# First stage of a linear-attention layer: six tiles by column halves of each weight, x on two queues ahead of the weights

**Profile.** The page is one execution under the profiler, slowest core; times in us unless marked ns, Lnnn a source line. Parts: engine busy times, 40 slices in busy tenths (PEclk is TensorE's granted clock), DMA queues, the critical chain, the costliest instruction groups (busy, mean ns, idle before and its releaser), DMA issues.

```text
span 973.5 us, 13552 instructions; the slowest of 8 cores (970.9 to 973.5 us)
## 1 busy us (share of the span) xinstructions
PE 946.2 (97%) x4912; PEld 433.6 (45%) x4912; DVE 485.0 (50%) x729; ACT 325.5 (33%) x450; POOL 17.2 (2%) x29
## 2 busy tenths in 40 slices
PE   2999999999999999999999999999999999999998
PEld 1444444444444444444444444444444444444443
DVE  4545556755468317714741671365157317614731
ACT  2254443444354107303510730274045107304510
POOL 3010000000010000000000000000000000000000
DMA  9859944434364130022012102700320130022011
GB/s 189 170 108 203 202 108 116 101 98 99 98 101 74 44 108 23 1 87 87 1 44 87 44 1 87 156 18 1 108 65 1 44 108 22 1 86 87 1 44 65
DMA packets 40337, 75.14 MB, mean 77 GB/s; under 512 B 19408, under 2 KB 19408, under 8 KB 40272
## 3 DMA queue, kind: packets, MB, share of 16 engines
q1 hardware_dynamic: 31312, 54.32, 18.4%
q0 software_dynamic: 8528, 18.88, 12.3%
q10 hardware_dynamic: 432, 1.08, 0.5%
HBM read 72.17 MB, written 16.78 MB: 91 GB/s over the span
## 4 chain that ended last, share of the span: by engine, by line
PE 95%; DMA 2%; DVE 1%; ACT 1%; issue 1%; ACTq 0%; DVEq 0%
PE p L835 23%; PE p L660 22%; PE p L800 22%; PE p L772 11%; PE p L824 11%; DMA s_wq<-x 2%; PE p L791 1%; PE p L813 1%; PE p L678 1%; PE p L650 1%; PE p L692 1%; ACT s_msk L406 0%; ACT s_msk L408 0%; DVE s_st L466 0%; ACT s_xnt L333 0%
## 5 line engine op out<-in xcount | busy, mean ns | idle before, releaser
L660 PE MATMUL p<-s_kvw,s_xnt 128*128 128x512 bf16 x1024 | 230.3, 382 | 5.5 <-ACT s_xnt L333 5.5
L800 PE MATMUL p<-s_xnt,s_win 128*128 128x512 bf16 x1024 | 231.4, 379 | 0.4 <-ACT s_wo L445 0.4
L835 PE MATMUL p<-s_kvw,s_msk 128*128 128x512 bf16 x1024 | 226.4, 379 | 0.0
L598 DVE TENSOR_TENSOR s_x<-p,s_x 128x1024 f32<-128x1024 f32 x31 | 38.0, 1224 | 244.4 <-PE p L835 244.4
L800 PEld LDWEIGHTS p<-s_xnt,s_win 128*128 128x128 bf16 x1024 | 100.1, 98 | 121.2 <-issue 0.8
L835 PEld LDWEIGHTS p<-s_kvw,s_msk 128*128 128x128 bf16 x1024 | 100.2, 98 | 120.8
L660 PEld LDWEIGHTS p<-s_kvw,s_xnt 128*128 128x128 bf16 x1024 | 99.4, 98 | 122.5 <-issue 9.4
L398 ACT ACTIVATE s_phi<-p,s_bcol 128x512 bf16<-128x512 f32 x64 | 43.8, 684 | 319.6 <-PE p L772 319.6
L824 PE MATMUL p<-s_wo,s_phi 128*128 128x512 bf16 x512 | 115.9, 379 | 0.0
L772 PE MATMUL p<-s_xnt,s_wq 128*128 128x512 bf16 x512 | 114.6, 379 | 0.0
L415 ACT ACTIVATE s_msk<-p,s_bcol 128x512 bf16<-128x512 f32 (+1 forms) x64 | 44.1, 689 | 103.5 <-DVE s_xn L573 102.0
(11 more groups left out here) (80 smaller groups left out, 478.9 us busy)
## 6 DMA issues: line engine op xcount, KB each, us to landing
s_x<-x SPq DMA_DIRECT2D x60, 512.0 KB, 4.0
y<-s_x SPq DMA_DIRECT2D x31, 512.0 KB, 2.8
s_wo<-wot POOLq DMA_DIRECT2D x2, 2048.0 KB, 21.0
s_win<-wint POOLq DMA_DIRECT2D x1, 4096.0 KB, 66.9
s_kvw<-woutt POOLq DMA_DIRECT2D x1, 4096.0 KB, 30.1
s_kvw<-wkt POOLq DMA_DIRECT2D x8, 256.0 KB, 18.9
s_kvw<-wvt POOLq DMA_DIRECT2D x8, 256.0 KB, 29.8
s_wq<-wqt POOLq DMA_DIRECT2D x1, 2048.0 KB, 37.3
```

The costliest lines, as they stand in the source:

```text
L660: i = T.matmul(pp[slot][:, 512 * half:512 * (half + 1)], s_xnt[g][:, 512 * c + 128 * q:512 * c + 128 * (q + 1)], s_w[:, 1024 * c + 512 * h ...
L800: i = T.matmul(pp[slot][:, 512 * ab:512 * (ab + 1)], s_win[:, 2048 * c + c0:2048 * c + c0 + 128], s_xnt[g][:, 512 * c:512 * (c + 1)], star ...
L835: i = T.matmul(pp[slot][:, 512 * half:512 * (half + 1)], s_msk[:, 512 * n + 128 * i_:512 * n + 128 * (i_ + 1)], s_wout[:, 1024 * n + 512 * ...
```

**Timings so far.**

| | before |
|---|---|
| median of 3 runs | 974.73 us (973.4 to 1004.05) |
| profiled execution, time | 974.59 us |
| its span on the slowest core | 973.5 us (cores 970.9 to 973.5) |
| TensorE busy | 946.2 us, 97% |
| VectorE / ScalarE / GpSimd busy | 50% / 33% / 2% |
| granted TensorE clock, every core | 1.0 |
| TensorE busy in 0 to 20 us / 20 to 30 us | 2.02 us / 7.94 us |
| mean busy share of the DMA engines, 8 to 40 us | 1.04 to 1.07 |

**Computes.**

```python
xn = layernorm(x)                                  # x: 16 x 2048 x 1024, f32
q, k, v = (heads16(xn @ W.T + b) for W, b in ((Wq, bq), (Wk, bk), (Wv, bv)))
q, k = (where(t > 0, t + 1, exp(t)) for t in (q, k))
kv = einsum('bhnd,bhnm->bhdm', k, v)               # per sequence and head
o = einsum('bhnd,bhdm->bhnm', q, kv) / max(einsum('bhnd,bhd->bhn', q, k.sum(2)), 1e-6)
attn = merge(o) @ Wo.T + bo
logits = xn @ W_in.T + b_in                        # 8 trees of 255 nodes, depth 7
path = nodes passed from the root, right where the node's logit > 0
ffn = (silu(logits) * path) @ W_out.T
y = x + attn + ffn
```

**Patch.** NF goes from 4 to 6, and each of the six tiles takes one bank at a time, for half of the columns. The order on TensorE becomes: the left column half of Wk for six tiles, in which each new tile is transposed, catches up on the chunks already used and then shares the next chunk; the right half of Wk; the two halves of Wv. Each weight is loaded as 16 transfers of 512 columns, left halves first, and only after tile 0 of x is in. Every one of the six x tiles is loaded as two column halves, on SyncE's and on ScalarE's queue. The load of the bias of K waits for a chunk of Wk, the tables and the bias of V follow the next x tiles, and these wait for chunks of the weights too. VectorE takes statistics and scaling of each tile in turn, where it had taken the next tile's statistics between them. The buffers of the six tiles lie in storage that is used later for other things. The diff, cut:

```diff
-NF = 4
+NF = 6
...
-    f_x = [s_wq[:, 2048 * i:2048 * (i + 1)].bitcast(F32) for i in range(NF)]
+    f_x = [s_xnt[4 + i // 2][:, 2048 * (i % 2):2048 * (i % 2 + 1)].bitcast(F32) for i in range(NF)]
     f_kf = [s_win[:, 2048 * i:2048 * (i + 1)].bitcast(F32) for i in range(NF)]
-    f_phik = [s_win[:, 8192 + 1024 * i:8192 + 1024 * (i + 1)] for i in range(NF)]
-    f_xn = [s_win[:, 12288 + 1024 * i:12288 + 1024 * (i + 1)] for i in range(NF)]
+    f_xn = [s_xnt[7][:, 1024 * i:1024 * (i + 1)] for i in range(4)]
+    f_xn += [s_win[:, 12288 + 1024 * i:12288 + 1024 * (i + 1)] for i in range(2)]
+    f_e = [s_win[:, 14336 + 1024 * i:14336 + 1024 * (i + 1)] for i in range(2)]
+    f_phik = [s_wq[:, 1024 * i:1024 * (i + 1)] for i in range(NF)]
     f_v = [s_wo[:, 1056 * i:1056 * (i + 1)] for i in range(NF)]
-    f_e = [s_wo[:, 4224 + 1024 * i:4224 + 1024 * (i + 1)] for i in range(2)]
...
-    d_wk = [sem(f"d_wk{c}") for c in range(8)]
-    d_wv = [sem(f"d_wv{c}") for c in range(8)]
+    d_wk = [[sem(f"d_wk{h}{c}") for c in range(8)] for h in range(2)]
+    d_wv = [[sem(f"d_wv{h}{c}") for c in range(8)] for h in range(2)]
...
+    def both(t, half=1):
+
+        return NF * half + t + 1 if t < NF else NF + t + 1
...
-        for t in (0, 2):
-            Y.dma_start(out=f_x[t], in_=x_d[128 * t:128 * (t + 1), :]).then_inc(d_xf[t], 16)
+        for t in range(NF):
+            Y.dma_start(out=f_x[t][:, 0:512], in_=x_d[128 * t:128 * (t + 1), 0:512]).then_inc(
+                d_xf[t], 16)
+        Y.wait_ge(d_wk[0][5], 16)
         Y.dma_start(out=s_bk1, in_=bass.AP(tensor=bk_d.tensor, offset=bk_d.offset,
                                            ap=[[0, 128], [1, D]])).then_inc(d_bk, 16)
+
+        def load_x(s):
+            t = s % NT
+            Y.dma_start(out=s_x[buf_x(s)], in_=x_d[128 * t:128 * (t + 1), :]).then_inc(
+                d_x[buf_x(s)], 16)
+
+        Y.wait_ge(d_wk[1][7], 16)
+        load_x(NF)
+        Y.wait_ge(d_wv[0][3], 16)
+        load_x(NF + 1)
+        Y.wait_ge(d_wv[0][7], 16)
+        load_x(NF + 2)
+        Y.dma_start(out=s_path, in_=path_d).then_inc(d_cst, 16)
+        Y.dma_start(out=s_thr, in_=thr_d).then_inc(d_cst, 16)
+        Y.dma_start(out=s_bcol, in_=bcol_d).then_inc(d_cst, 16)
         for a in range(2):
             Y.dma_start(out=s_bv[64 * a:64 * a + 64, :],
                         in_=bass.AP(tensor=bv_d.tensor, offset=bv_d.offset + 512 * a,
                                     ap=[[0, 64], [1, 512]])).then_inc(d_bv, 16)
-
-        def load_x(s):
-            t = s % NT
-            Y.dma_start(out=s_x[buf_x(s)], in_=x_d[128 * t:128 * (t + 1), :]).then_inc(
-                d_x[buf_x(s)], 16)
-
-        Y.wait_ge(d_wk[7], 16)
-        for s in range(NF, NF + 3):
-            load_x(s)
-        Y.dma_start(out=s_path, in_=path_d).then_inc(d_cst, 16)
-        Y.dma_start(out=s_thr, in_=thr_d).then_inc(d_cst, 16)
-        Y.dma_start(out=s_bcol, in_=bcol_d).then_inc(d_cst, 16)
         for t in range(NF, NT):
             Y.wait_ge(v_xn, t + 1)
             if t >= TPB:
@@ -283,10 +293,14 @@
 
     def prog_pool():
         G = nc.gpsimd
+
+        G.wait_ge(d_xf[0], 32)
...
-                G.dma_start(out=s_w[:, 1024 * c:1024 * (c + 1)],
-                            in_=w_d[128 * c:128 * (c + 1), :]).then_inc(ds[c], 16)
+            for half in range(2):
+                for c in range(8):
+                    G.dma_start(out=s_w[:, 1024 * c + 512 * half:1024 * c + 512 * (half + 1)],
+                                in_=w_d[128 * c:128 * (c + 1), 512 * half:512 * (half + 1)]).then_inc(
+                                    ds[half][c], 16)
 
...
         S = nc.scalar
         S.dma_start(out=s_ident, in_=ident_d).then_inc(d_ident, 16)
-        for t in (1, 3):
-            S.dma_start(out=f_x[t], in_=x_d[128 * t:128 * (t + 1), :]).then_inc(d_xf[t], 16)
+        for t in range(NF):
+            S.dma_start(out=f_x[t][:, 512:1024], in_=x_d[128 * t:128 * (t + 1), 512:1024]).then_inc(
+                d_xf[t], 16)
         S.preload_act_table_set(SET_LN)
         S.wait_ge(v_cns, 1)
...
+
+        def copy_v_half(t, half):
+            S.wait_ge(t_v, both(t, half))
+            S.copy(heads(v_of(t))[:, 8 * half:8 * half + 8, 0:64],
+                   bank(t).rearrange("p (h j) -> p h j", h=8)).then_inc(a_v, 1)
...
         for t in range(NF):
             rstd(t)
-        for t in range(NF):
-            copy_xt(t, 2 * t)
+            copy_xt(t, t)
         for t in range(NF):
             exp_k(t)
+        for t in range(NF):
+            copy_v_half(t, 0)
         for t in (NF, NF + 1):
             rstd(t)
-        for t in range(NF):
-            copy_v(t, t)
-            if t == 1:
-                copy_xt(NF, 0)
+        copy_xt(NF, 6)
+        for t in range(NF):
+            copy_v_half(t, 1)
...
-                V.wait_ge(d_xf[t], 16)
+                V.wait_ge(d_xf[t], 32)
...
+        def add_bk_half(t, half):
+            c = slice(512 * half, 512 * (half + 1))
+            V.wait_ge(t_k, both(t, half))
+            V.tensor_tensor(kf_of(t)[:, c], bank(t), s_bk1[:, c], ALU.add).then_inc(v_kf, 1)
...
-        ln_stats(0)
-        for t in range(1, NF):
+        for t in range(NF):
             ln_stats(t)
-            ln_apply(t - 1)
-        ln_apply(NF - 1)
+            ln_apply(t)
         V.wait_ge(d_bk, 16)
         V.tensor_scalar(s_bk1, s_bk1, 1.0, None, ALU.add).then_inc(v_bk1, 1)
         V.wait_ge(v_bk1, 1)
         for t in range(NF):
-            add_bk(t, t)
+            add_bk_half(t, 0)
+        for t in range(NF):
+            add_bk_half(t, 1)
             if t > 0:
                 max_k(t - 1)
         max_k(NF - 1)
         for t in (NF, NF + 1):
             ln_stats(t)
             ln_apply(t)
-        V.wait_ge(d_cst, 48)
-        V.tensor_scalar(s_bq1, s_bcol[:, 0:8], 1.0, None, ALU.add).then_inc(v_bq1, 1)
...
+            if t == TPB:
+                V.wait_ge(d_cst, 48)
+                V.tensor_scalar(s_bq1, s_bcol[:, 0:8], 1.0, None, ALU.add).then_inc(v_bq1, 1)
...
+        def proj_half(t, half, s_w, chunks):
+            g, q = t // 4, t % 4
+            for c in chunks:
+                i = T.matmul(bank(t), s_xnt[g][:, 512 * c + 128 * q:512 * c + 128 * (q + 1)],
+                             s_w[:, 1024 * c + 512 * half:1024 * c + 512 * (half + 1)],
+                             start=(c == 0), stop=(c == 7))
+            return i
...
             T.wait_ge(v_phik, t + 1)
-            T.wait_ge(a_v, t + 1)
+            T.wait_ge(a_v, both(t))
             if t == 0:
-                T.wait_ge(a_v, NF)
+
+                T.wait_ge(a_xt, NF + 1)
...
-        for pair in ((0, 1), (2, 3)):
-            for t in pair:
-                transpose_xn(t, 2 * t)
-            for t in pair:
-
-                T.wait_ge(a_xt, t + 1)
-                proj(t, t, s_wk, lo, d_wk if t == 0 else None)
-        for t in range(NF):
-            proj(t, t, s_wk, hi, d_wk if t == 0 else None).then_inc(t_k, 1)
-        for t in range(NF):
-            T.wait_ge(v_kf, t + 1)
-            proj(t, t, s_wv, lo, d_wv if t == 0 else None)
-        for t in range(NF):
-            proj(t, t, s_wv, hi, d_wv if t == 0 else None).then_inc(t_v, 1)
-            if t == 1:
-                T.wait_ge(a_v, 1)
-                transpose_xn(NF, 0)
+
+        for t, chunks in enumerate(((0,), (1,), (2,), (3,), (4,), ())):
+            transpose_xn(t, t)
+            T.wait_ge(a_xt, t + 1)
+            for c in range(t):
+                proj_half(t, 0, s_wk, (c,))
+            for c in chunks:
+                T.wait_ge(d_wk[0][c], 16)
+                for r in range(t + 1):
+                    proj_half(r, 0, s_wk, (c,))
+        T.wait_ge(d_wk[0][5], 16)
+        for t in range(NF):
+            proj_half(t, 0, s_wk, (5,))
+        for t in range(NF):
+            if t == 0:
+                T.wait_ge(d_wk[0][6], 16)
+                T.wait_ge(d_wk[0][7], 16)
+            proj_half(t, 0, s_wk, (6, 7)).then_inc(t_k, 1)
+        for chunks in (lo, hi):
+            for t in range(NF):
+                if chunks is lo:
+                    T.wait_ge(v_kf, both(t, 0))
+                for c in chunks:
+                    if t == 0:
+                        T.wait_ge(d_wk[1][c], 16)
+                    i = proj_half(t, 1, s_wk, (c,))
+                if chunks is hi:
+                    i.then_inc(t_k, 1)
+        for half in range(2):
+            for chunks in (lo, hi):
+                for t in range(NF):
+                    if chunks is lo and half == 0:
+                        T.wait_ge(v_kf, both(t, 1))
+                    elif chunks is lo:
+                        T.wait_ge(a_v, both(t, 0))
+                    for c in chunks:
+                        if t == 0:
+                            T.wait_ge(d_wv[half][c], 16)
+                        i = proj_half(t, half, s_wv, (c,))
+                    if chunks is hi:
+                        i.then_inc(t_v, 1)
```

(42 more changed lines are left out.)

**Effect.** The kernel now needs 0.98% more time.

The changed kernel takes 983.76 us (median of 4 runs, 983.37 to 984.35) against 974.73 us for the kernel before; the ratio is 1.0098, 95% interval 1.0082 to 1.0114. It is slower by 9 us where 2 to 3 us faster was forecast. The ratios of this document leave out executions in a slower state, of which one of before at 1004.05 us is an example, and so does the 974.73 us (975.4 us with it).

The account below looks back on a forecast made before the run. TensorE was taken to bound the program, with only the start able to move the time: 4.4 - 1.2 - 1.2 = 2 us off 974.73 us, a little more if x comes quickly; predicted 972.0 us, range 967.0 to 976.5 us.

Parts of the forecast that it names:

- 4.4 us won at the start: TensorE before the dense stretch: nine more matmuls done (2.0 us), two transposes at 0.6 us, 1.2 us of earlier start.
- The pace of the first six tiles: First stage: statistics and scaling in series on VectorE, 3.3 us a tile; sixth tile normalised near 25.5 us, copied near 28 us.
- its strongest rival: First stage: late weights and broken early bursts keep matmuls at 391 ns into the dense stretch, 5 us lost, 978 us.
- The arrival of x: Start of the kernel: first tile of x, at 6.60 us before, expected near 5.5 us without the weights beside it.
- The two waits given back: TensorE at the sixth tile in K's second half and before the seventh tile's transposes: about 1.2 us lost at each.
- The additions in the second half of K: VectorE's half-width add (about 0.7 us) and 1.22 us maximum, against TensorE's 0.87 us a tile: about 1.2 us lost.
- the seventh tile's rstd behind six copies: ScalarE, after six copies of V's first half: wait before the seventh tile's transposes grows from 1.3 to about 2.5 us.

**Why the prediction was wrong.**

The prediction was 972 us: 4.4 us won at the start, 1.2 us each given back at two later waits, 2 us in all off 974.73 us and a little more allowed. The time was 983.76 us.

- **The pace of the first six tiles, the step that failed.** The prediction took 3.3 us a tile from the series of statistics and scaling on VectorE and let TensorE's small bursts run beside it for nothing, so that the sixth tile would be copied near 28 us. The trace has the tiles scaled 4.5 us apart (12.01 to 34.55 us for six) and the sixth copied at 39.2 us. The reason is the order of TensorE's instructions. It takes the transposes of a tile only behind the matmuls of the one before, then waits 1.25 us for ScalarE's copy; and ScalarE computes the next tile's rstd only behind that copy. Each tile so costs the sum of matmuls, transposes and copy. This is the main cause of the slower kernel: with the transposes issued one tile ahead, and normalisation in the order of before, the kernel took 974.49 us, all of the 9 us back, with everything else of the change in place. Neither order alone did it: TensorE's gave 979.81 us, that of normalisation 983.37 us. With both, the tiles were scaled some 2.3 us apart and the sixth was copied at 27.5 us. That this meets the forecast 28 us is luck: it started later and went faster than forecast.

- **The level of the clock.** The prediction had it as its strongest rival, matmuls at 391 ns carried on by broken bursts, and priced it at 978 us. (The 391 ns were a mean: in the kernel before, most of those 16 matmuls start 427 ns apart and the last few 217 ns.) It is true and a part of the cause: on the slowest core the matmuls come 427 ns apart until about 37 us, on others until 26 to 37 us, and with added matmuls on zeroes filling the waits they came 217 ns apart and the stretch from first matmul to dense shrank from 21.3 to 15.8 us (17.8 to 15.8 us on core 0). But it comes with the order: with the transposes issued one tile ahead and normalisation in the order of before, nothing was added and the full level was there by about 24 us. How much of the 9 us each of the two would cost without the other is not shown. The Trainium skill, "TensorE: Matmul & The Clock Gate", section "Part 1: The HAM clock gate", says that the array starts at half rate and that activity releases it, and gives 426.7 and 215.7 ns between matmuls of 512 columns; the 427 and 217 ns of these traces agree.

- **The arrival of x, a second term that failed.** Near 5.5 us was expected for the first tile, since the weights no longer go beside it; it came at 9.6 us, against 6.6 us before (6.8 to 9.8 us over the cores, against 4.8 to 6.8 us). The weights do not decide this: issued at once, they left the tile at 9.5 us. In the prediction's own sum these 4.1 us, from 5.5 to 9.6 us, move the sixth copy from 28 to 32 us and leave 0.3 us of the 4.4 us; the pace makes the other 7 us up to the measured 39.2 us. Against the kernel before, the late arrival cost nothing at the first transposes (13.09 against 13.29 us): there VectorE took the second tile's statistics first.

- **The weights.** Their wait for the first tile was not priced. TensorE idled 3.9 us ahead of its first matmul; without the wait for the tile the first matmul came 2.8 us earlier, what was left of the idle time being the wait for the copy, and the kernel took 981.82 us, so this is worth about 2 of the 9 us. With the transposes one tile ahead and normalisation in the order of before, the next tile's transposes fill most of that time: TensorE waited 0 to 1.3 us for the chunk.

- **The two waits given back.** The additions in the second half of K were put at 1.2 us and measured 0.7 us; the seventh tile's rstd behind six copies was put at 2.5 us and measured 2.2 us. Both mechanisms were right. What was not foreseen is that behind the second the granted clock falls on six of eight cores (on four with the transposes ahead and normalisation in the order of before), so that the 48 matmuls there take up to 12.2 us instead of 10.5 us; on the slowest core of the changed kernel it did not fall, so this is no part of its 8.7 us. With the rstd moved ahead of the copies the second wait and the fall behind it both went, and the time fell from 974.49 to 971.58 us. So a gain of the size the prediction argued for exists; it needs three orders that the change doesn't have.

- **The bias of K.** Its load behind a chunk of Wk was put at nothing. In the changed kernel it cost nothing, since TensorE came late itself; with the transposes ahead and normalisation in the order of before TensorE waited 0.5 us for it on the slowest core, with the rstd moved as well 2.4 us on one core.

**What to carry to other kernels.**

When work is cut finer so that it can start earlier, write down the order of each engine's instructions for two steps and follow one item round: an engine that takes the next item's preparation behind this item's work makes a loop out of what looked like a pipeline, and its length is the sum of the stages, not the longest. Where the chain of waits alternates between engines in the same pattern, issue one item ahead on every engine of the loop; moving it on one alone may show nothing (0.4 us here) or half (4.0 us), and both 9.3 us. The short bursts between waits at the start took 427 ns a matmul here, not the 217 ns of the dense stretch: price such bursts so. And hold a transfer back only for one that it is shown to delay: here the weights' wait for the first tile cost 2 us, and the tile came no earlier for it.

**What the runs showed of the hardware.**

The level of the clock at the start is not in the granted-clock column, which reads 1.00 for 20 to 40 us of the changed kernel; it is read from the distance of the matmuls, 427 ns. A later fall is in the column. Windows of after on two cores (us, busy time and count of PE, PEld, DVE, ACT and POOL, then PE clock, DMA share and GB/s):

```profile
core 0: us, PE busy (x) PEld busy (x) DVE busy (x) ACT busy (x) POOL busy (x), PEclk, DMA share, GB/s
60.00:70.00 10.00, 7.77 (x36) 3.51 (x34) 3.58 (x7) 4.22 (x10) 0.00 (x0) 0.83 0.25 68
...
core 4: us, PE busy (x) PEld busy (x) DVE busy (x) ACT busy (x) POOL busy (x), PEclk, DMA share, GB/s
60.00:70.00 10.00, 7.77 (x42) 3.64 (x41) 5.68 (x9) 5.10 (x10) 0.00 (x0) 1.00 0.04 12
```

Both cores idle 2.23 us there. On core 0, as on five others, the clock is then lower for part of the window; on cores 4 and 5 it is not. From the seventh tile's transposes to the eighth's it is 17.9 us on core 0 and 16.25 us on core 4: the same wait costs some 1.7 us more or nothing, from core to core. What sets cores 4 and 5 apart is not shown.

A tile of x at the head of two queues (behind the 32 KB of the identity on one), with the weights held back, was not served ahead of those behind it. It was in at 9.6 us, and at 9.5 us on the same core with the weights not held back. The DMA view of after, 0 to 80 us in 2 us steps, has moved (136 + 182 + 147 + 223) x 2 us = 1.4 MB by 10 us, nearly three of the 0.52 MB tiles:

```profile
GB/s 0 136 182 147 223 385 343 221 169 167 145 152 193 272 173 115 134 162 195 262 170 227 237 247 174 63 7 4 0 0 0 0 0 0 61 209 223 39 0 0
```

Whether fewer tiles in the queue would bring the first one earlier was not tried.
